# First-layer biases of the last 34 expert tiles: from TensorE products to columns on ScalarE and VectorE

### What does this kernel compute?

```python
gate_logits = x @ Wg + bg
top_vals, top_idx = jax.lax.top_k(gate_logits, 2)
w = jax.nn.softmax(top_vals, axis=-1)
combine = jnp.sum(jax.nn.one_hot(top_idx, 8) * w[..., None], axis=-2)
h = jnp.einsum('td,edh->eth', xf, W0) + b0[:, None, :]               # hidden width 512
g = jax.nn.silu(jnp.einsum('td,edh->eth', xf, W1) + b1[:, None, :])
y = jnp.einsum('eth,ehd->etd', h * g, W2) + b2[:, None, :]
out = jnp.einsum('te,etd->td', combine, y)
```

### Which lines change?

For every tile whose unit is computed behind the last scans (11 tiles of the seventh sequence, 23 of the eighth) the product of the bias rows with a selector, which opened each PSUM bank of `g` and `h`, is gone. Instead SyncE loads each tile's b1 and b0 as columns, 128 partitions x 4 values each, with two more DMAs. ScalarE copies `g` out in four 128x128 pieces that add their column, and VectorE does `(h + column) * g_act` in four pieces. The bias rows are still loaded, since the second layer's bias stays a product.

```diff
+def by_columns(q, i):
+    return q * STEPS + start_of(i // 2) >= (B - 2) * STEPS + STEPS
+
+def columns_before(q, i):
+    at = q * TILES + i
+    return sum(by_columns(*divmod(n, TILES)) for n in range(at % RING, at, RING))
...
+        columns = sb("columns", [P, RING, 2, HB])
+        columns_loaded = [sem(f"columns_loaded_{i}") for i in range(RING)]
...
                 sp.dma_start(w_of(at, "h"), a["W0"][bass.ds(e, 1), :, :].rearrange("o d h -> d (o h)")).then_inc(done, 16)
+                if by_columns(q, i):
+                    for part, name in enumerate(("b1", "b0")):
+                        sp.dma_start(columns[:, slot, part, :],
+                                     a[name][:, bass.ds(e, 1), :].rearrange("p o j -> p (o j)")).then_inc(columns_loaded[slot], 16)
                 sp.dma_start(w2[:, slot], a["W2"][bass.ds(e, 1), :, :].rearrange("o (j p) d -> p (o j) d", p=P)).then_inc(done, 16)
...
-                    pe.matmul(bank, bias[:, slot, part * P:(part + 1) * P], which[:], start=True, stop=False,
-                              skip_group_check=True)
+                    apart = by_columns(q, s)
+                    if not apart:
+                        pe.matmul(bank, bias[:, slot, part * P:(part + 1) * P], which[:], start=True, stop=False,
+                                  skip_group_check=True)
                     for j in range(HB):
                         mm = pe.matmul(bank[:, j * P:(j + 1) * P], w[:, j * P:(j + 1) * P],
-                                       xsT[:, s // 2 % 2, s % 2, :], start=False, stop=(j == HB - 1),
+                                       xsT[:, s // 2 % 2, s % 2, :], start=apart, stop=(apart or j == HB - 1),
                                        skip_group_check=True)
...
-                    act.activation(g_act[:, s % 2, :], bank, ACT.Copy).then_inc(left, 1)
+                    if by_columns(q, s):
+                        slot = tile_index(q, s) % RING
+                        act.wait_ge(columns_loaded[slot], 16 * 2 * (columns_before(q, s) + 1))
+                        for j in range(HB):
+                            ins = act.activation(g_act[:, s % 2, j * P:(j + 1) * P], bank[:, j * P:(j + 1) * P],
+                                                 ACT.Identity, bias=columns[:, slot, 0, j:j + 1])
+                    else:
+                        ins = act.activation(g_act[:, s % 2, :], bank, ACT.Copy)
+                    ins.then_inc(left, 1)
...
-                dve.tensor_tensor(hg[:, i % 2, :], scratch[:, nth % BANKS, :], g_act[:, i % 2, :],
-                                  ALU.mult).then_inc(scratch_free[nth % BANKS], 1)
+                if by_columns(q, i):
+                    slot = tile_index(q, i) % RING
+                    dve.wait_ge(columns_loaded[slot], 16 * 2 * (columns_before(q, i) + 1))
+                    for j in range(HB):
+                        at = slice(j * P, (j + 1) * P)
+                        ins = dve.scalar_tensor_tensor(hg[:, i % 2, at], scratch[:, nth % BANKS, at], columns[:, slot, 1, j:j + 1],
+                                                       g_act[:, i % 2, at], ALU.add, ALU.mult)
+                else:
+                    ins = dve.tensor_tensor(hg[:, i % 2, :], scratch[:, nth % BANKS, :], g_act[:, i % 2, :], ALU.mult)
+                ins.then_inc(scratch_free[nth % BANKS], 1)
```

### What did one profiled run look like?

One profiled execution on the slowest core, in us unless ns is written; L12 is line 12 of the kernel. 1 busy time (PEld: TensorE's weight loads), 2 busy tenths in 40 slices (PEclk: granted clock), 3 DMA queues, 4 the chain that ended last, 5 costly groups with the idle time before them and its releaser, 6 DMA issues. The chain is left out here.

```text
span 2542.3 us, 41619 instructions
## 1 busy us (share of the span) xinstructions
PE 2121.4 (83%) x12906; PEld 1573.5 (62%) x12906; DVE 1882.2 (74%) x2557; ACT 1944.0 (76%) x3638; POOL 1971.4 (78%) x1394
## 2 busy tenths in 40 slices
PE   6787767988889888888888888888888898888994
PEld 3555545666666666666666566666666676667762
DVE  3999987887877787776877788777777778785211
ACT  6888866887887878888787978878788887776342
POOL 4999988777988779886889769887798878894312
PEclk8898788998999989998999989999899989999996
DMA  5444435665566656566566655665566666665762
GB/s 174 165 159 162 152 119 192 206 211 174 190 222 201 191 194 207 182 215 181 190 205 210 195 184 185 220 212 179 188 209 201 209 197 195 201 203 170 217 198 67
DMA packets 325644, 478.42 MB, mean 188 GB/s; under 512 B 32024, under 2 KB 207408, under 8 KB 325424
## 3 DMA queue, kind: packets, MB, share of 16 engines
q1 hardware_dynamic: 317232, 458.97, 56.7%
q0 software_dynamic: 8192, 16.79, 2.1%
HBM read 445.82 MB, written 29.83 MB: 187 GB/s over the span
## 5 line engine op out<-in xcount | busy, mean ns | idle before, releaser
L1102 POOL TENSOR_TENSOR state<-state,rows_bc 128x1024 f32<-128x1024 f32 x512 | 1204.5, 2360 | 122.0 <-DVE last L1291 107.2
L663 PE MATMUL y_acc<-ident,state 128*128 128x128 f32 x4096 | 572.2, 286 | 125.2 <-POOL state L1102 124.7
L663 PEld LDWEIGHTS y_acc<-ident,state 128*128 128x128 f32 x4096 | 489.9, 148 | 179.7 <-POOL state L1102 152.9
L1283 DVE TENSOR_TENSOR_SCAN state<-decay,last,drive 128x512 f32<-128x512 f32 x400 | 501.5, 1274 | 108.0 <-ACT decay L852 52.6
L1283 DVE TENSOR_TENSOR_SCAN state<-decay,drive 128x512 f32<-128x512 f32 x400 | 477.7, 1215 | 90.1 <-ACT decay L852 74.0
L1091 POOL TENSOR_TENSOR drive<-dtu,rows_bc 128x512 f32<-128x512 f32 x288 | 367.8, 1277 | 74.8 <-DMA rows_bc<-bc_rows 70.4
L805 PE MATMUL scratch<-xsT,w 128*128 128x128 f32 x2704 | 403.1, 293 | 0.0
L805 PEld LDWEIGHTS scratch<-xsT,w 128*128 128x128 f32 x2704 | 337.6, 196 | 88.5 <-issue 88.5
L840 ACT ACTIVATE decay<-dt,a_neg 128x512 f32<-128x512 f32 x512 | 361.4, 713 | 20.3 <-POOL dt L1109 19.2
L1260 DVE TENSOR_TENSOR drive<-dtu,rows_bc 128x512 f32<-128x512 f32 x512 | 348.9, 681 | 3.2 <-DMA rows_bc<-bc_rows 0.3
L696 PE MATMUL scratch<-xnT,in_u 128*128 128x512 f32 x512 | 270.4, 677 | 58.5 <-DVE place L1345 32.6
(11 more groups left out here) (153 smaller groups left out, 2981.8 us busy)
## 6 DMA issues: line engine op xcount, KB each, us to landing
rows_bc<-bc_rows SPq DMA_DIRECT2D x512, 512.0 KB, 4.4
w<-in_W SPq DMA_DIRECT2D x522, 256.0 KB
xs<-x_sorted SPq DMA_DIRECT2D x184, 64.0 KB, 3.9
y_sorted<-ys SPq DMA_DIRECT2D x88, 128.0 KB, 3.9
rows_bc<-in_W SPq DMA_DIRECT2D x30, 256.0 KB
xn<-in_x SPq DMA_DIRECT2D x8, 512.0 KB, 7.7
res<-in_x SPq DMA_DIRECT2D x8, 512.0 KB, 6.3
out<-x SPq DMA_DIRECT2D x8, 512.0 KB, 5.2
```

Of the source, the lines that this page charges most:

```text
L663: mm = pe.matmul(y_acc[:, i, h * P:(h + 1) * P], state[:, k % 4, h, i * P:(i + 1) * P], ident[:], start=False, stop=(n == N - 1), is_trans ...
L1102: pool.tensor_tensor(state[:, k % 4], state[:, k % 4], rows_bc[:, row(q, k), 1:2, :].to_broadcast([P, NH, CH]), ALU.mult).then_inc(product ...
L1283: dve.tensor_tensor_scan(state[:, k % 4, h, :], decay, drive, last[:, n, h:h + 1] if s % NC else 0.0, ALU.mult, ALU.add).then_inc(scan_rea ...
```

### What were the times without the change?

| | before |
|---|---|
| time, median of 3 runs | 2542.82 us (2538.04 to 2543.62) |
| time of the profiled execution | 2544.19 us |
| its span | 2542.3 us |
| busy share: TensorE, VectorE, ScalarE, GpSimd | 83%, 74%, 76%, 78% |
| TensorE busy from 2390 to 2410 us | 19.98 of 20 us, granted clock 1.00, DMA share 0.88 |
| TensorE busy from 2410 to 2430 us | 16.28 of 20 us, granted clock 0.83, DMA share 0.62 |
| TensorE busy from 2430 to 2450 us | 18.15 of 20 us, granted clock 1.00, DMA share 0.68 |
| TensorE busy from 2470 to 2490 us | 20.00 of 20 us, granted clock 1.00, DMA share 0.74 |
| ScalarE and VectorE busy from 2470 to 2490 us | 7.78 and 2.77 us |
| the eight 128x128 products of one tile's `g` or `h` in the chain of waits | 1.09 us |
| one ScalarE activation 128x128 with a scale from a column (line 1013) | 391 ns |

### What happened to the run time?

Change in run time: +0.37%.

The changed kernel takes 2554.32 us (median of 20 runs, 2548.53 to 2562.78) against 2545.14 us (median of 20 runs, 2538.04 to 2555.55) for the kernel before on the same chips: a ratio of 1.0037, 95% interval 1.0026 to 1.0048. It is slower by about 9 us. The profiled execution of the changed kernel took 2552.61 us.

The account below looks back on a forecast made before the run. The prediction took TensorE to bound the kernel behind the last scans, and SyncE's issues to exceed its unit time after the change. It summed 2542.8 + 6 - 3 - 3 + 2 to about 2545 us, range 2531 to 2556 us.

Parts of the forecast that it names:

- SyncE's time a unit: Behind the last scans: 7.16 us a unit plus four DMA issues, 1.9 us, make 9.0 us, above TensorE's 8.3 us.
- The delay of 6 us: In the eight or so units TensorE paces, SyncE's added issues cost about 0.7 us each, 6 us in all.
- The credits of 3 us and 3 us: Some 3 us gained between 2410 and 2450 us, where TensorE idles, and some 3 us in the last two units.
- the second credit: The last two units, whose loads are already out, gain some 3 us.
- The 2 us for short packets and ScalarE's longer queue: The 256 short packets a tile and ScalarE's longer queue were said to cost perhaps 2 us.
- The pieces on ScalarE and VectorE: Both engines can carry them: four ScalarE pieces add about 1 us a tile, over half of each unit is idle.
- The rival, that loads run far enough ahead: SyncE's loads stay ahead, 10 to 15 of 21.8 us come through, about 2530 us; faster by over 0.2%: 0.30.
- the 21.8 us of bias products: 68 bias products of 0.32 us each leave TensorE's chain, 1.28 us of each unit, leaving about 7.05 us.

### Why the time fell in the forecast range, and which terms were off

**The main cause.** The change was slower by 0.37% (0.26% to 0.48%), 9 us, because two more DMAs for each of 34 tiles took SyncE's slack and made it the pace of most of the last 23 tiles, and this cost more than the missing bias products gave. Four numbers show it. With the two loads alone added to the kernel before, it was slower by 0.50% (0.33% to 0.67%). With the loads taken out of the changed kernel, and every piece on ScalarE and VectorE left in, it was faster than the kernel before by 0.22% (0.06% to 0.38%). And SyncE's time alone did most of the damage. A second value load a tile, no DMA at all, added 0.61 us a tile and cost 0.29% (0.12% to 0.47%). Two loads of 8 partitions, with a ninth of the packets, added 0.89 us a tile and cost 0.35% (0.15% to 0.54%).

**SyncE's time a unit: right.** The prediction had added four issues of 0.47 us to a unit's 7.16 us and come to 9.0 us, against 8.3 us of TensorE. In the changed kernel two tiles in a row take 4.81 us (with the loads of `xs`, W1 loads at 2460.80 and 2465.61) and 4.38 us (with the store), 9.19 us a unit. From the first to the last W1 load of the last sequence SyncE waited 8.4 of 109.0 us, before 22.4 of 101.3. TensorE's waits for weights over the 190 us behind the last scan rose from 0.2 to 20.3 us. Over the last five units the changed kernel took 49.1 us, and the kernel before with the two loads alone 49.2 us: there the bias products made no difference to the time, which is what SyncE as the pace means.

**The delay of 6 us: less than half of what was measured.** The prediction put 0.7 us a unit on eight units. In the last five units the delay was 7.3 us, nearly 1.5 us a unit (9.8 us instead of 8.4), and in the first four and a half 8.2 us: 15.5 us together. The sum had taken SyncE's bare issue time as the unit's time; the waits that remain in its queue (4.4 of the 49.1 us) came on top.

**The credits of 3 us and 3 us: one too small, one too large.** The prediction counted 3 us back where TensorE stood idle for the gathered rows, from 2410 to 2450 us. There, between the 10th and the 13th W1 load, the changed kernel gained 7.9 us (15.1 instead of 23.0), and the delay of the units ahead was all but gone at the 13th load (59.9 us behind the first, before 59.5). How much of the 7.9 us is the missing bias products and how much this execution is open: with the loads alone the stretch took 20.5 us, without loads and bias products 18.4. Of the second credit, for the last two units, 1.4 us came (19.5 to 18.1 us from the last W1 load to the first gather). So the right range is in part luck: the kernel lost more than twice the forecast delay, and more than the forecast came back in the middle. The sum had +2 us, the stretch behind the last scan grew by 7.3 us and the runs by 9.

**The 2 us for short packets and ScalarE's longer queue: not resolved.** 128 partitions instead of 8 cost 0.15%, 4 us, inside the intervals. TensorE's wait for ScalarE's copies of `g` stayed as it was in the changed kernel (1.8 us, before 1.9).

**The pieces on ScalarE and VectorE: right.** Their unit was said to fit. Four copies back to back took 1.14 us and four products of `h` 1.08 us, and removing only the loads made the kernel faster.

**The rival, that loads run far enough ahead: false.** It would have needed SyncE to have slack. In the changed kernel the chain of waits goes through the issues at 2470.98 to 2472.41 us, the landing of the W2 of that tile 3.29 us later, and TensorE's products at 2475.75 us. A tile's first product waits for all four of its loads, and the columns stood ahead of the last of them. Whether the same loads behind W2 would cost less was not tried.

**What the prediction left out: the clock.** TensorE did not only wait. Before, it was granted 0.94 of full speed over the 190 us behind the last scan; after, 0.87. A pause of 2.67 us for weights was followed by eight products in 1.66 us at a granted clock of 0.65 and eight in 2.08 us at 0.50, that is 1.2 GHz; the next eight, at 1.00 or 2.4 GHz, took 1.16 us. Not every pause was followed by a fall: behind one of 2.27 us, ending at 2466.52 us, eight products took 1.16 us. With the loads alone added to the kernel before, the stretch behind the last scan grew by 13.7 us with only 6.6 us of waits for weights, and the clock over 190 us was 0.88, so part of that loss is likely slower products; it was not measured apart. The Trainium skill, "TensorE: Matmul & The Clock Gate", section "HAM oscillation — how this bites in real kernels", describes a kernel whose waits for DMAs let TensorE fall to the half clock again and again. This trace agrees with that pattern in part: 10 waits for weights and a mean clock of 0.87, but no fall behind some of them.

**Why the 21.8 us of bias products were worth so little.** Even with no column load at all, the kernel gained 5.6 us by the ratio, a quarter, and 2.75 us by the medians. Its trace shows TensorE 23.9 us less busy over 190 us (171.98 to 148.11), and the time turned into waits: 10.6 us for weights (0.2 before), 7.1 us for ScalarE's copies of `g` (1.9 before), at a clock of 0.89. The last sequence's first W1 load comes 66.3 us behind the last scan (66.6 before). In both kernels the 16 scatters of its rows start 43 to 44 us behind the last scan and end 2.8 to 3.0 us ahead of that load, and the products removed ahead of it brought nothing. In the last five units it took 44.0 us, more than the 41.8 of the kernel before. SyncE then has slack (it waited 23.2 of 102.7 us from the first to the last W1 load, 13.4 of them for slots). Why the weights were late even so was not tried; a kernel with more slots would tell.

**What stays open.** Two loads of 128 partitions cost 0.50% and two of 8 cost 0.35%; their intervals overlap. One load with 9,248 short packets cost 0.19% (0.04% to 0.34%), the value load that took the same time 0.29%. Packets are thus not the main cause; by the medians of the first pair 0.15 of the 0.50% may be theirs, and the intervals allow none or more than that. In the kernels without bias products the split is no sharper: the value load added there gave 1.0010 (0.9996 to 1.0025), the two small loads 1.0010 (0.9990 to 1.0031), the one large load 0.9999 (0.9983 to 1.0015). The cuts at the 10th and 13th load are from one execution of each kernel.

### What carries over to other kernels?

A queue that only issues DMAs has a time per unit of work like any engine: add up its issues and value loads from the timeline before hanging more on it, and compare with the engine that paces the loop (here 7.16 us against 8.3 us, which left room for about two more issues a unit, and four were added; even two a unit cost 0.19%). The Trainium skill, "DMA: Bandwidth & Descriptors", section "Issuing engines are not separate DMA queues", calls the sequencer's time to start a DMA usually small beside the DMA itself; here two loads of 2 KB took 0.98 us of SyncE's time, and that time decided. Time taken from the pacing engine is a gain only up to the next limit, and where the engine then waits, it may lose part of its clock as well.

### What did the runs show of the hardware that was not expected?

- The issue time hardly depended on the size of the load: mostly 0.33 to 0.39 us for a 256 KB load and for one of 2 KB, starts 0.43 to 0.53 us apart. Loads of 8 partitions saved a tenth of what two loads of 128 took (0.89 against 0.99 us a tile).
- A value load of one number into a register added about 0.76 us between two issues, more than a DMA's issue.
- GpSimd's loads of the same 128 pieces of 16 bytes made 32 packets each, SyncE's 144 (2,176 and 9,793 packets for 68 loads).
- The part of the kernel that no edit touched, up to the last scan, varied from 2304.5 to 2330.7 us between the profiled executions. Differences of 10 us between kernels show in single executions only when the stretch behind it is taken by itself, and even that stretch and the ratio of the timed runs didn't always agree (a second value load without bias products: 227.8 us, near the kernel without it, and yet 0.32% above it by the ratios).
